# Seven shared batches before the expert loop, and one accumulator added by an identity product on TensorE

## The edit

One more shared batch (number 6) is computed before the expert loop, between the same banks as the others, so only batch 7 is left behind the loop. The last eight experts scatter to accumulators 0, 1, 2, 0, 1, 2, 0, 1 rather than 0, 1, 2, 0, 1, 0, 1, 0. The accumulators are read in the order 3, 2, 0 and last 1, rather than 3, 2, 1 and last 0.

VectorE no longer adds accumulator 2. TensorE adds it, by a product with the identity, onto the banks of the overflow product; the first of these products waits for the whole accumulator. The gate `th[:, 1:2]`, which was applied as VectorE read those banks, is applied earlier, to `owT` and to the shared hidden values of batch 7. Accumulator 3 is added in three pieces, two inside the loop and one of four batches behind it, rather than in three inside the loop.

```diff
-SH_EARLY = 6
+SH_EARLY = 7
-LAST_ACCS = (0, 1, 2, 0, 1, 0, 1, 0)
-LAST_READ = 0
-READ_ORDER = (3, 2, 1)
-
-EARLY_ADDS = {E - 2: (0, 2), E - 1: (2, 5), E: (5, B)}
+LAST_ACCS = (0, 1, 2, 0, 1, 2, 0, 1)
+LAST_READ = 1
+READ_ORDER = (3, 2, 0)
+
+EARLY_ADDS = {E - 1: (0, 2), E: (2, 4)}
...
             shared_next(5)
+            shared_down(4)
+            shared_next(6)
             pe.wait_ge(ow_ready, B)
             pe.wait_ge(x95_ready, 1)
...
-            shared_down(4)
             shared_down(5)
+            shared_down(6)
...
             pe.wait_ge(y_ready, E)
-            shared_down(SH_EARLY, ps_ov(SH_EARLY))
             for n in range(STORES):
                 pe.wait_ge(r_stored[n], 16 * (E // YRING))
             for b in range(B):
-                if b == B - 1:
-                    shared_down(B - 1, ps_ov(B - 1))
-                ins = mm(ps_ov(b), owT[:, b * P:(b + 1) * P], r_sb[:, :], start=(b < SH_EARLY), stop=True)
+                if b >= SH_EARLY:
+                    shared_down(b, ps_ov(b))
+                mm(ps_ov(b), owT[:, b * P:(b + 1) * P], r_sb[:, :], start=(b < SH_EARLY), stop=False)
+                if b == 0:
+                    pe.wait_ge(acc_in[READ_ORDER[1]], 16)
+                ins = mm(ps_ov(b), ident[:, :], acc_sb[READ_ORDER[1]][:, b, :], start=False, stop=True)
                 if b % 2:
                     ins.then_inc(ov_ps, 1)
...
-                a.copy(owT[:, n * T // 2:(n + 1) * T // 2], ps_owT(n)).then_inc(owT_ready, 1)
+                a.activation(owT[:, n * T // 2:(n + 1) * T // 2], ps_owT(n), ACT.Copy, scale=th[0:E, 1:2]
+                             ).then_inc(owT_ready, 1)
...
-                V.scalar_tensor_tensor(out=x1[:, part(n), :], in0=ps_ov_pair(n), scalar=th[:, 1:2], in1=x1[:, part(n), :],
-                                       op0=ALU.mult, op1=ALU.add).then_inc(ovx_ready, 1)
+                V.tensor_tensor(x1[:, part(n), :], x1[:, part(n), :], ps_ov_pair(n), ALU.add).then_inc(ovx_ready, 1)
...
-            shared_h(SH_EARLY)
-            add_acc(READ_ORDER[1], 0, B, len(EARLY_ADDS))
-            shared_h(SH_EARLY + 1)
+            for b in range(SH_EARLY, B):
+                shared_h_late(b)
+            add_acc(READ_ORDER[0], 4, B, 0)
```

More of the change, by code:

```diff
@@ L958, in shared_h, with shared_h_late @@
                                 ALU.mult).then_inc(sh_h, 1)
+            def shared_h_late(b):
+                dve.wait_ge(sh_silu, b * 2 + 1)
+                at_least(dve, sh_d_ps, b - 1)
+                V.scalar_tensor_tensor(out=h_sh[b % 2][:, :, :], in0=sg_sh[b % 2][:, :, :], scalar=th[:, 1:2],
+                                       in1=ps_sh(b)[:, :, 1, :], op0=ALU.mult, op1=ALU.mult).then_inc(sh_h, 1)
+                dve.wait_ge(sh_silu, b * 2 + 2)
+                V.scalar_tensor_tensor(out=h_rest[b % 2][:, :], in0=sg_rest[b % 2][:, :], scalar=th[0:SH_REST, 1:2],
+                                       in1=ps_rest(b)[:, 1, :], op0=ALU.mult, op1=ALU.mult).then_inc(sh_h, 1)
             def shared_add(b):
@@ L1017, in _ @@
             shared_add(4)
+            shared_h(6)
             shared_add(5)
+            shared_add(6)
             def add_acc(k, b0, b1, done):
```

## The program it belongs to

```python
x = x + tanh(g_xattn[0]) * attention(layernorm(x), ctx)         # one head, ctx and x as keys and values
n = layernorm(x)                                                # 1024 tokens x 256
scores = softmax(n @ gate.T)                                    # 64 experts; 3 of 8 groups, then the best 6
slot = expert * 96 + min(position in the expert's list, 95)     # beyond 95, tokens share the last slot
out  = (silu(buf @ Wg.T) * (buf @ Wu.T)) @ Wd.T                 # per expert: 96 slots, inner width 176
y    = sum over the 6 chosen of weight * out[slot]
shared = (silu(n @ Sg.T) * (n @ Su.T)) @ Sd.T                   # every token, inner width 352
x = x + tanh(g_ffn[0]) * (y + shared)
```

## The kernel as it stood

| Measure | Value |
|---|---|
| Profiled execution, its own time / its span | 269.97 / 268.2 us |
| PE busy / DVE / ACT / POOL | 249.3 / 150.1 / 96.9 / 146.6 us |
| PE busy from 114 to 240 us | 126.0 of 126.0 us, granted clock 1.00 |
| Granted PE clock, 96-102 / 102-108 / 108-114 us | 0.94 / 0.78 / 1.00 |
| PE busy after 260 us | 0.0 us |
| Read of an accumulator of 1024 KB, issue to landing | 6.0 us |
| Last DVE instruction, the final add of part 3 | 264.97 to 265.66 us |

### One profiled run, no edit

The page is one execution under the profiler, slowest core; times in us unless marked ns, Lnnn a source line. Parts: engine busy times, 40 slices in busy tenths (PEclk is TensorE's granted clock), DMA queues, the critical chain, the costliest instruction groups (busy, mean ns, idle before and its releaser), DMA issues.

```text
span 268.2 us, 5854 instructions
## 1 busy us (share of the span) xinstructions
PE 249.3 (93%) x1871; PEld 220.4 (82%) x1871; DVE 150.1 (56%) x755; ACT 96.9 (36%) x270; POOL 146.6 (55%) x135
## 2 busy tenths in 40 slices
PE   8899999999989949999999999999999999998970
PEld 2788899999877929888998888888888888886950
DVE  5345777776772415555555555555555555556566
ACT  5555555543410211333333333333333333332200
POOL 8100067777777720666666666666664766665700
PEclk9999999999999997999999999999999999999995
DMA  6999999999999542699999999999999999977476
GB/s 203 384 413 388 390 249 349 356 403 408 362 343 334 219 104 65 193 300 311 286 273 275 288 246 306 281 288 279 296 290 272 268 314 285 248 190 205 93 224 221
DMA packets 38893, 75.15 MB, mean 280 GB/s; under 512 B 5168, under 2 KB 25014, under 8 KB 38864
## 3 DMA queue, kind: packets, MB, share of 16 engines
q1 hardware_dynamic: 29120, 62.83, 72.8%
q0 software_dynamic: 9472, 11.90, 21.0%
q10 hardware_dynamic: 272, 0.07, 0.1%
HBM read 50.82 MB, written 24.97 MB: 283 GB/s over the span
## 4 chain that ended last, share of the span: by engine, by line
DMA 33%; POOL 16%; issue 12%; PE 5%; POOLq 1%; DVE 1%; SPq 0%; ACT 0%; DVEq 0%
DMA acc<-ctx_all,tok 29%; POOL acc L442 12%; POOL slot_rows L431 4%; PE bank L648 3%; DMA x_sb<-acc 2%; DMA rows<-slot_rows 1%; PE bank L685 1%; PE bank L680 1%; DMA slot_rows<-rows,slot 1%; PE bank L663 1%; SPq L382 0%; POOLq L441 0%; POOLq L442 0%; POOLq L111 0%; DVE x L1060 0%
## 5 line engine op out<-in xcount | busy, mean ns | idle before, releaser
L442 POOL DMA_INDIRECT acc<-ctx_all,tok x64 | 92.9, 1451 | 66.1 <-ACT ctx_all L825 24.6
L648 PEld LDWEIGHTS bank<-xT,gu_ring 128*112 128x112 f32 (+1 forms) x768 | 95.3, 185 | 7.4 <-DVE xT L1038 1.0
L648 PE MATMUL bank<-xT,gu_ring 128*112 128x96 f32 (+1 forms) x768 | 100.5, 268 | 0.9 <-DVE xT L1038 0.9
L431 POOL DMA_INDIRECT slot_rows<-rows,slot x48 | 47.1, 980 | 41.2 <-DVE rows L944 26.8
L817 ACT ACTIVATE sg<-bank 112x192 f32<-112x192 f32 x64 | 21.1, 330 | 95.0 <-PE bank L648 95.0
L1051 DVE TENSOR_TENSOR h<-sg,bank 112x96 f32<-112x96 f32 x64 | 16.3, 254 | 60.2 <-ACT sg L817 60.2
L680 PE MATMUL bank<-d_main,h 112*96 112x256 f32 x128 | 38.3, 381 | 0.5 <-DVE h L1052 0.5
L685 PE MATMUL bank<-d_rem,h 96*96 96x256 f32 x128 | 38.2, 380 | 0.0
L825 ACT ACTIVATE ctx_all<-bank,wslot 96x256 f32<-96x256 f32 x64 | 30.0, 469 | 7.8 <-PE bank L685 1.2
L663 PEld LDWEIGHTS bank<-ident,rows 96*128 96x128 f32 x128 | 17.8, 141 | 12.1 <-issue 4.1
L1038 DVE COPY xT<-bank 128x192 f32<-128x192 f32 x64 | 22.9, 357 | 5.6 <-PE bank L663 3.6
(11 more groups left out here) (141 smaller groups left out, 306.2 us busy)
## 6 DMA issues: line engine op xcount, KB each, us to landing
gu_ring<-in_w_gu SPq DMA_DIRECT2D x32, 704.0 KB, 6.7
d_main<-in_w_d SPq DMA_DIRECT2D x32, 224.0 KB, 7.3
slot_rows<-fill SPq DMA_DIRECT2D x2, 3264.0 KB, 19.4
rows<-slot_rows SPq DMA_DIRECT2D x32, 204.0 KB, 8.0
d_rem<-in_w_d SPq DMA_DIRECT2D x32, 128.0 KB, 8.7
acc<-zeros SPq DMA_DIRECT2D x4, 1024.0 KB
acc<-ctx_all,tok POOLq DMA_INDIRECT x64, 7.4
gu_ring<-acc SPq DMA_DIRECT2D x1, 1024.0 KB, 6.0
```

The costliest lines, as they stand in the source:

```text
L431: g.indirect_dma_start(out=slot_rows, out_offset=bass.IndirectOffsetOnAxis(ap=slot[:, b, k:k + 1], axis=0), in_=rows[:, b, :], in_offset=N ...
L442: g.indirect_dma_start(out=accs[k], out_offset=bass.IndirectOffsetOnAxis(ap=tok[:, e:e + 1], axis=0), in_=y[:, e % YRING, :], in_offset=No ...
L648: ins = mm(ps_gu(e % 2)[0:m, c, :], gu_ring[:, e % WRING, k, m0:m0 + m], xT[e % 2][:, k, :], start=(k == 0), stop=(k == KD - 1))
```

## Expected

TensorE bounds the loop; scatter, accumulator read, adds and store bound the tail. Accumulator 2's wait gives back the scatter's gain: an end at 268 to 270 us, less the front's 1.2, predicted as 267.9 us (265.0 to 270.6).

## Measured

Slower: a run takes 4.4% more time than it did.

The changed kernel took 284.55 us as the median of four runs, against 273.22 us for the kernel before in the same comparison; the ratio is 1.0437, with a 95% interval of 1.0224 to 1.065, so it is slower. Every ratio in this document compares the fast executions alone (here 279.0 and, from a fifth run, 281.33 us with 267.82 and 269.05 us), so it is not the quotient of the medians. The profiled execution took 279.0 us and has a span of 277.3 us, 9.1 us more than the 268.2 of before.

The account below looks back on a forecast made before the run.

Parts of the forecast that it names:

- The front: At the expert loop's start: batch 6 fills TensorE's idle 3.77 us, clock stays up, loop ends about 1.2 us earlier.
- The last scatter leaves the old chain 1.6 us earlier: Tail: the last scatter waits for expert 60's landing instead of 61's, starting near 249.7 us rather than 251.3.
- The read of accumulator 2 holds the first identity product until about 256 us: Tail: accumulator 2 receives expert 61, landed at 249.95 us; its read takes about 6 us, delaying TensorE until about 256.
- 18 products of 0.45 us, 8 us in all: Tail, TensorE after accumulator 2's read: some 18 products take 8 us, so the last bank is full at 264 us.
- The clock may fall after the idle wait, for 1.7 us more: Tail, TensorE: after an idle 5 us the clock may fall as at the front, adding 1.7 us.
- The strongest way to slower: Tail: accumulator 2's read lands at 258 us on shared queues and TensorE's products run at low clock, giving 271.5 us.

## Looking back

### Why the prediction was wrong

The forecast was no change, 267.9 us with a range of 265.0 to 270.6; measured were 284.55 us and a ratio of 1.0437 (1.0224 to 1.065).

The main cause is TensorE in the tail, the stretch from the loop's last down product to the end. It stood idle for 3.2 us until accumulator 2 had been read, and its granted clock fell from 1.00 to 0.50 (2.4 to 1.2 GHz). Behind the wait come 15 products, identity (128 rows) and overflow (64 rows) in turn, and batch 7's shared down product; they set the end and took 19.9 us, all of it at that clock. With the wait filled by spare products, and nothing else changed, the clock stayed at 1.00, the same work took 10.8 us, and the kernel's ratio to the one before was 1.0011 (0.9924 to 1.0099). That the clock stayed down goes with the alternation: with the wait left idle and the overflow operands padded with zeros to 128 rows, so that overflow and identity products have equal rows, the clock fell too but came back, and the work took 9.8 us; with both, 8.0 us. The Trainium skill, TensorE: Matmul & The Clock Gate, Part 1, has the array drop from 2.4 to 1.2 GHz after an idle stretch; the fall to 0.50 here agrees.

Point by point:

- *The front: the seventh early batch fills TensorE's idle time and keeps the clock up, for a loop that ends 1.2 us earlier.* Right in kind, a little small. The granted clock is 1.00 from 102 to 108 us, where it had been 0.78; by 106 us the loop's products ran 0.95 us earlier, and the last down product began 1.73 us earlier.
- *The last scatter leaves the old chain 1.6 us earlier.* Right, and more: it started at 247.74 us instead of 251.33, and is no longer in the chain that ended last.
- *The read of accumulator 2 holds the first identity product until about 256 us in the times of the trace before, so about 254.8 with the front's gain of 1.2.* Right in kind; the read landed at 253.25 us, 1.5 us sooner.
- *Behind it 18 products of 0.45 us, 8 us in all.* This step failed. The duration came from a run of seven overflow products one after another, all of 64 rows, at the full clock. In the changed kernel the overflow products stand between products of 128 or 96 rows, and at every change to or from 64 rows the weight load waits, 0.33 us at the full clock and 0.65 us at half: a product takes 0.62 us at the full clock and 1.15 us at half, against 0.43 and 0.86 us when all have 128 rows. So the work takes 10.8 us even at the full clock, and not 8. The rows for that were in the trace before, as shown below. The Trainium skill, TensorEngine Tiling (Array Packing), Key Properties, states that a change of tiling mode drains TensorE; the pauses here agree with that if a product of 64 rows counts as another mode than one of 128, which no run here shows.
- *The clock may fall after the idle wait, for 1.7 us more.* It did fall, but this term was mis-sized, and it is the largest miss: it cost 19.9 - 10.8 = 9.1 us. It was priced as at the loop's start of the kernel before, where the granted clock was below 1.00 only between 101 and 105 us. Here it did not come back in 19.9 us of products. With the overflow operands padded to 128 rows, after an even longer idle wait of 5.9 us, it was back after 3.6 us of products, and there the low clock cost 9.8 - 8.0 = 1.8 us, about what was forecast. So it is the alternation of 64 and 128 rows that kept the clock down; whether by its pauses or by the 64-row products themselves stays open. The same alternation did not bring a full clock down when the wait was filled.
- *The strongest way to slower: a late read, and products at the low clock, 271.5 us.* The direction and half the mechanism were there, but the read was early and the price of the low clock was too small even by the prediction's own terms: from 258 us, with 1.4 us of adds and 2.5 of store behind, 271.5 leaves some 10 us for the products, where 18 of 0.45 us at half the clock are 16 us.

The two pauses of the kernel before that bear on the duration of a product, 0.33 us each, in the timeline of its weight loads (start, duration, instruction, idle before): the first is at a change from 96 to 64 rows, the second at one from 64 to 128.

```profile
254.57 2.88 PEld L700 LDWEIGHTS bank<-r_sb,owT 64*128 64x128 f32 x14 [0.33 <-issue]
...
257.79 0.73 PEld L570 LDWEIGHTS bank<-sdT_sb,h_sh 128*128 128x128 f32 x4 [0.33 <-issue]
```

Taken back alone, with accumulator 2 added on VectorE and all else of the change kept, the identity products leave 270.86 us and a ratio of 0.9967 (0.9903 to 1.0031). What the change gains at the front and on the scatters is not seen in that time: its tail of 22.0 us in one profile and 20.4 in another is about the 20.8 us of before. The front's gain stands in its trace, 1.64 us (last down product at 245.79 us against 247.43). Behind it a read of accumulator 2 that took 6.90 us held up VectorE, whose adds set the end. Whether TensorE waits in the loop for late rows of the slot table more often with these parts of the change is not settled: of the executions without the identity products 4 of 4 took 273 us or more in one comparison, against 3 of 7 of the kernel before, and 4 of 12 in the larger one, against 12 of 17. What makes the rows late was not tried.

### What to carry to other kernels

Before giving work to TensorE at the end of a kernel, look at what it does just before: behind an idle wait, take its products at half the clock, and do not count on the clock's return because TensorE shows as busy. Here it was back after 3.6 us of products of equal rows, and not in 19.9 us of alternating ones. A product's duration read from a run of equal products does not hold for a list that changes the number of rows at each step: at the full clock it was 0.62 us instead of 0.43. Zeros that make the rows equal took the pauses out; an order that groups equal products was not run. Filling the wait alone was enough to bring the kernel back to the time of before, and none of the runs made it faster than that.

### What the runs showed of the hardware that was not expected

A TensorE that the rows show as busy can stay at half the clock: 4.00 of 4.00 us busy in each window from 256 to 272 us, with a granted clock of 0.50 in all of them, while products of 64 and 128 rows alternated. The same list stayed at 1.00 where it began at 1.00 (256 to 264 us with the wait filled). With the 64-row operands padded to 128 rows a clock that had fallen came back after 3.6 us of products. And at a change from 96 to 128 rows in the shared down product the weight loads follow each other within 0.02 us (at 94.40 us in the kernel before), while at one from 64 to 128 rows they pause for 0.33 us at the full clock.
